# Routing weights by broadcast DMA, and two matmuls in plain fp32, in a fused transformer layer

**Trace summary.** How to read it: one execution, slowest core, us unless ns; L and a number is a source line. 1 busy time by engine, 2 the same in 40 slices (tenths; PEclk the granted TensorE clock), 3 DMA queues, 4 the chain that set the end, 5 groups by cost and what they waited for, 6 DMA issues and landing times.

```text
span 792.9 us, 10965 instructions
## 1 busy us (share of the span) xinstructions
PE 660.0 (83%) x3016; PEld 449.4 (57%) x3016; DVE 632.4 (80%) x1669; ACT 396.1 (50%) x697; POOL 400.3 (50%) x381
## 2 busy tenths in 40 slices
PE   4567669798997899787997899888898899799896
PEld 3445446565664666565665566565565666566564
DVE  5985866888888898889888798789987897778453
ACT  2513534564455735565455635556456633464452
POOL 2613443556455654557455655466554543454443
PEclk9656858999999999999999899999999999999898
DMA  7100010000110002000020002000020002000100
GB/s 212 53 1 0 28 54 1 0 2 14 39 54 0 0 13 93 0 0 13 32 61 0 0 13 93 0 0 6 8 67 1 2 14 67 1 0 14 40 3 25
DMA packets 29692, 20.27 MB, mean 26 GB/s; under 512 B 2288, under 2 KB 27824, under 8 KB 29664
## 3 DMA queue, kind: packets, MB, share of 16 engines
q1 hardware_dynamic: 29664, 19.93, 8.2%
HBM read 11.54 MB, written 4.19 MB: 20 GB/s over the span
## 4 chain that ended last, share of the span: by engine, by line
DVE 31%; PE 28%; issue 20%; ACT 9%; POOL 9%; DVEq 1%; DMA 1%; POOLq 0%; SPq 0%; ACTq 0%
DVE un L919 5%; DVE ghi L1009 4%; POOL hid_l L839 4%; DVE glo L1012 4%; ACT u L610 3%; PE psR L342 2%; PE psY L313 2%; DVE gu L1106 2%; PE psA L313 2%; POOL rstd_x L795 2%; PE psA L315 2%; PE psA L314 2%; PE psB L313 2%; DVE st_h L908 2%; PE psB L315 2%
## 5 line engine op out<-in xcount | busy, mean ns | idle before, releaser
L839 POOL TENSOR_TENSOR hid_l<-hid,hid_h 128x512 fp32r<-128x512 f32 x144 | 186.1, 1292 | 255.4 <-ACT hid_h L696 254.7
L689 ACT ACTIVATE g<-psA 128x512 f32<-128x512 f32 x128 | 75.6, 591 | 105.3 <-PE psA L315 104.7
L1106 DVE TENSOR_TENSOR gu<-psB,g 128x512 f32<-128x512 f32 x128 | 87.5, 684 | 50.1 <-ACT g L689 30.3
L696 ACT ACTIVATE hid_h<-hid 128x512 fp32r<-128x512 f32 x144 | 90.3, 627 | 69.8 <-DVE hid L1115 58.5
L1115 DVE TENSOR_TENSOR hid<-psC,gu 128x512 f32<-128x512 f32 x128 | 87.7, 685 | 7.1 <-PE psC L491 4.6
L313 PE MATMUL psY<-hid_h,w_h 128*128 128x512 f32 x144 | 71.5, 496 | 7.8 <-POOL hid_l L839 7.5
L1009 DVE CAST ghi<-gf 128x512 fp32r<-128x512 f32 x64 | 47.3, 739 | 26.1 <-ACT gf L660 26.0
L1012 DVE TENSOR_TENSOR glo<-gf,ghi 128x512 fp32r<-128x512 f32 x56 | 61.7, 1102 | 1.9
L313 PE MATMUL psA<-h_h,w_h 128*128 128x512 f32 x128 | 57.7, 451 | 0.8 <-ACT g L689 0.5
L491 PE MATMUL psC<-combT,sel 48*128 48x512 bf16 x128 | 50.0, 391 | 9.6 <-DVE hid L1115 7.1
L314 PE MATMUL psY<-hid_h,w_l 128*128 128x512 f32 x144 | 57.7, 400 | 0.0
(11 more groups left out here) (219 smaller groups left out, 1604.8 us busy)
## 6 DMA issues: line engine op xcount, KB each, us to landing
xa<-in_x SPq DMA_DIRECT2D x16, 256.0 KB, 3.3
xb<-in_x SPq DMA_DIRECT2D x16, 256.0 KB, 4.2
Xo<-X SPq DMA_DIRECT2D x8, 512.0 KB, 3.1
out<-o SPq DMA_DIRECT2D x16, 256.0 KB, 2.3
X<-in_w1T SPq DMA_DIRECT2D x1, 512.0 KB, 5.5
Xo<-in_w3T SPq DMA_DIRECT2D x1, 512.0 KB, 6.3
h2T<-in_w2T SPq DMA_DIRECT2D x1, 512.0 KB, 6.4
xg<-in_wmod SPq DMA_DIRECT2D x1, 384.0 KB, 3.2
```

Of the source, the lines that this page charges most:

```text
L689: act.activation(g[:, n % 2, :], psA[:, :], ACT.Silu).then_inc(silu_done, 1)
L696: act.activation(hid_h[rows, n % 3, :], hid[rows, n % 3, :], ACT.Copy).then_inc(hid_hi, 1)
L839: pool.tensor_tensor(hid_l[:, n % 3, :], hid[:, n % 3, :], hid_h[:, n % 3, :].bitcast(F32), ALU.subtract).then_inc(hid_lo, 1)
L1106: dve.tensor_tensor(gu[:, n % 2, :], psB[:, :], g[:, n % 2, :], ALU.mult).then_inc(gu_ready, 1)
```

**Timings so far.**

- time, median of 3 runs (lowest, highest): 795.94 us (794.77, 800.62)
- the profiled execution: its time, its span: 794.66 us, 792.9 us
- busy: TensorE (PE), VectorE (DVE), GpSimd (POOL), ScalarE (ACT): 660.0, 632.4, 400.3, 396.1 us
- idle of DVE before `gu`, of POOL before `hid_l`: 50.1, 255.4 us
- chain that ended last: DVE, PE, issue, ACT, POOL: 31, 28, 20, 9, 9% of the span
- DMA: 20.27 MB, 8.2% of 16 engines' span
- mean granted clock of TensorE: 0.933 of full speed

**Reference program.**

```python
x = L0_attn_x                                            # (8, 1024, 128)
h = _layernorm(x) * (1 + ca) + sa
x = x + ga * _L0_attn_ref(h, ...)                        # causal linear attention, then the MLP:
    h = jax.nn.gelu(_linear(h, f1_w, f1_b), approximate=False)
    x = x + _linear(h, f2_w, f2_b)
h = _layernorm(x) * (1 + cb) + sb
x = x + gb * _L0_ffn_ref(h, ...)                         # the experts:
    scores = sigmoid(xf @ gate_w.T)                      # 2 of 4 groups, then 4 of 16 experts per token
    comb = zeros((T, E)).at[arange(T)[:, None], idx].add(weights)
    h = silu(einsum('td,eid->tei', xf, w1)) * einsum('td,eid->tei', xf, w3)
    y = einsum('tei,edi,te->td', h, w2, comb)            # comb: routing weight per token and expert
    z = silu(xf @ ws1.T) * (xf @ ws3.T) @ ws2.T
```

**Modification.** The spreading matmul with `sel` and the three bfloat16 parts of the routing weights go. Instead VectorE writes the weights once in fp32 in the order (q, half, unit, tile), one transpose turns them, ScalarE copies them out, and they go to device memory, from where DMA broadcasts each row to 64 partitions (`cb`, 4.2 MB a step, in rows of 2 and of 6 units). GpSimd multiplies `hid` by `cb` (`c_weigh`) where it made the rest `hid_l` before. The down matmul of the experts and the second MLP matmul (`f2`) take unsplit fp32 operands, so that the splits of `hid` and of the gelu's result go, with one of the two VectorE multiplies per unit. Routing and what leads to it stand one slot or more earlier.

```diff
+        combT = sb("combT", [P, P])
+        cb = sb("cb", [P, 2, UNITS, W])
...
         hid = sb("hid", [P, 3, W])
-        hid_h = sb("hid_h", [P, 3, W], F32R)
-        hid_l = sb("hid_l", [P, 3, W], F32R)
+        hidc = sb("hidc", [P, 3, W])
...
+
+            def store_out(c, q):
+                stand_alone(sp, out_ready, 2 * c + q + 1)
+                sp.dma_start(rows_of(out_v, q, c), o[:, q, :, :]).then_inc(stored[q], 16)
+
+            def load_comb(c, s):
+
+                stand_alone(sp, combT_ready, s + 1)
+                sp.dma_start(a["comb_rows"], combT[:, :]).then_inc(comb_out, 16)
+                stand_alone(sp, comb_out, 16 * s + 16)
+                for q in range(2):
+                    if c is not None:
+                        stand_alone(sp, hidc_ready, 2 * UNITS * c + UNITS * q + UNITS)
+                    for part, units in enumerate((slice(0, FIRST), slice(FIRST, UNITS))):
+                        for half in range(2):
+                            rows = slice(F * half, F * half + F)
+                            cols = slice(units.start * W, units.stop * W)
+                            sp.dma_start(cb[rows, q, units, :].rearrange("p u t -> p (u t)"),
+                                         a["comb_units"][q, half, cols].partition_broadcast(F)).then_inc(cb_in[q][part], 16)
...
                 if c is not None:
-                    for q in range(2):
-                        stand_alone(sp, out_ready, 2 * c + q + 1)
-                        sp.dma_start(rows_of(out_v, q, c), o[:, q, :, :]).then_inc(stored[q], 16)
+                    store_out(c, 0)
+                if s is not None:
+                    load_comb(c, s)
+                if c is not None:
+                    store_out(c, 1)
                 if s is not None:
...
-                pe.wait_ge(g_hi, 2 * FC * s + i + 1)
-                wait_glo(pe, s, i)
-                product(psR[:, q, :], f2_h[:, j, :], f2_l[:, j, :], ghi[:, i % 3, :], glo[:, i % 3, :],
-                        start=(j == 0), stop=(j == FC - 1)).then_inc(f2_ps, 1)
+                pe.wait_ge(gelu_done, 2 * FC * s + i + 1)
+                pe.matmul(psR[:, q, :], f2[:, j, :], gf[:, i % GF, :], start=(j == 0), stop=(j == FC - 1)).then_inc(f2_ps, 1)
...
-            def a_parts(s):
-                stand_alone(pe, parts_ready, s + 1)
-                wb = psR[:, 1, :].bitcast(BF16)
-                for k in range(8):
-                    last = pe.transpose(wb[0:3 * E, k * P:(k + 1) * P], parts[:, k, :], ident_b[:, :])
-                last.then_inc(parts_ps, 1)
+            def a_combT(s):
+                stand_alone(pe, comb_ready, s + 1)
+                pe.transpose(psR[:, 1, 0:P], comb[:, :, :, :, :].rearrange("p q h u t -> p (q h u t)"), ident[:, :]).then_inc(combT_ps, 1)
...
                 q, uu = n // ALLU, n % ALLU
-                pe.wait_ge(hid_hi, 2 * ALLU * c + n + 1)
-                pe.wait_ge(hid_lo, 2 * ALLU * c + n + 1)
+                if uu < UNITS:
+                    pe.wait_ge(hidc_ready, 2 * UNITS * c + UNITS * q + uu + 1)
...
                     pe.wait_ge(out_ready, 2 * c)
-                rows = slice(0, P) if uu < UNITS else slice(F, P)
-                product(psY[:, :], w2_h[rows, uu, :], w2_l[rows, uu, :], hid_h[rows, n % 3, :], hid_l[rows, n % 3, :],
-                        start=(uu == 0), stop=(uu == UNITS)).then_inc(w2_ps, 1)
+                if uu < UNITS:
+                    w, x = w2[:, uu, :], hidc[:, n % 3, :]
+                else:
+                    w, x = w2[F:P, uu, :], hsh[F:P, :]
+                pe.matmul(psY[:, :], w, x, start=(uu == 0), stop=(uu == UNITS)).then_inc(w2_ps, 1)
...
-                    if c is not None and 1 <= n < 2 * ALLU and not mlp:
-                        c_comb(c, n)
...
-                    c_comb(s, 0)
+                    if s is not None and n == 16:
+                        a_combT(s)
...
                 act.wait_ge(f1_ps, 2 * FC * s + i + 1)
-                if i >= 2:
-                    act.wait_ge(g_hi, 2 * FC * s + i - 1)
-                    wait_glo(act, s, i - 2)
-                act.activation(gf[:, i % 2, :], (psA, psB)[i % 2][:, :], ACT.Gelu,
+                if i >= GF:
+                    act.wait_ge(f2_ps, 2 * FC * s + i - GF + 1)
+                act.activation(gf[:, i % GF, :], (psA, psB)[i % 2][:, :], ACT.Gelu,
...
             def a_combT(s):
-                act.wait_ge(parts_ps, s + 1)
-                act.activation(combT[:, :], psR[0:3 * E, 1, :].bitcast(BF16), ACT.Copy).then_inc(combT_ready, 1)
+                act.wait_ge(combT_ps, s + 1)
+                if not (isinstance(s, int) and s == 0):
+                    act.wait_ge(comb_out, 16 * s)
+                act.activation(combT[:, :], psR[:, 1, 0:P], ACT.Copy).then_inc(combT_ready, 1)
...
-            def c_hi(c, n):
-                act.wait_ge(hid_ready, 2 * ALLU * c + n + 1)
-                rows = slice(0, P) if n % ALLU < UNITS else slice(F, P)
-                act.activation(hid_h[rows, n % 3, :], hid[rows, n % 3, :], ACT.Copy).then_inc(hid_hi, 1)
-
...
                             c_silu(c, n)
-                        if c is not None and 1 <= n <= 2 * ALLU and not hi_first and n != 5:
-                            c_hi(c, n - 1)
                     if p is not None and n == 0:
                         p_norm(p, 0)
...
-            def c_lo(c, n):
-
-                pool.wait_ge(hid_hi, 2 * ALLU * c + n + 1)
-                pool.tensor_tensor(hid_l[:, n % 3, :], hid[:, n % 3, :], hid_h[:, n % 3, :].bitcast(F32),
-                                   ALU.subtract).then_inc(hid_lo, 1)
+            def c_weigh(c, n):
+
+                q, uu = n // ALLU, n % ALLU
+                if uu == UNITS:
+                    return
+                if uu in (0, FIRST):
+                    pool.wait_ge(cb_in[q][uu > 0], 32 * c + 32)
+                pool.wait_ge(hid_ready, 2 * ALLU * c + n + 1)
+                pool.wait_ge(w2_ps, W2_BASE + 2 * ALLU * c + n - 2)
+                pool.tensor_tensor(hidc[:, n % 3, :], hid[:, n % 3, :], cb[:, q, uu, :], ALU.mult).then_inc(hidc_ready, 1)
 
...
-            def a_ghi(s, i):
-                dve.wait_ge(gelu_done, 2 * FC * s + i + 1)
-                dve.tensor_copy(ghi[:, i % 3, :], gf[:, i % 2, :]).then_inc(g_hi, 1)
-                if i not in GLO_POOL:
-                    dve.wait_ge(g_hi, 2 * FC * s + i + 1)
-                    dve.tensor_tensor(glo[:, i % 3, :], gf[:, i % 2, :], ghi[:, i % 3, :].bitcast(F32),
-                                      ALU.subtract).then_inc(g_lo_dve, 1)
 
...
-                    last = dve.tensor_tensor(parts[:, :, 2 * E:3 * E], rest[:, :, :], parts[:, :, E:2 * E], ALU.subtract)
-                    last.then_inc(parts_ready, 1)
+                    for q, half in ((0, 0), (0, 1), (1, 0), (1, 1)):
+                        tiles = slice(q * TILES, (q + 1) * TILES)
+                        last = dve.scalar_tensor_tensor(out=comb[:, q, half, :, :].rearrange("p u t -> p t u"),
+                                                        in0=marked[:, tiles, half:E:2], scalar=CHOSEN / 2,
+                                                        in1=score[:, tiles, half:E:2], op0=ALU.is_ge, op1=ALU.mult)
+                    last.then_inc(comb_ready, 1)
                     return
                 last.then_inc(route, 1)
...
                 q, uu = n // ALLU, n % ALLU
                 dve.wait_ge(silu_done, 2 * ALLU * c + n + 1)
                 if uu == UNITS:
-                    dve.tensor_tensor(hid[F:P, n % 3, :], psC[F:P, :], g[F:P, n % 2, :], ALU.mult).then_inc(hid_ready, 1)
+                    if q:
+                        dve.wait_ge(w2_ps, W2_BASE + 2 * ALLU * c + ALLU)
+                    dve.tensor_tensor(hsh[F:P, :], psC[F:P, :], g[F:P, n % 2, :], ALU.mult).then_inc(hid_ready, 1)
                     return
                 i = 2 * UNITS * c + UNITS * q + uu + 1
                 dve.wait_ge(w3_ps, i)
-                dve.tensor_tensor(gu[:, n % 2, :], psB[:, :], g[:, n % 2, :], ALU.mult).then_inc(gu_ready, 1)
-
-            def c_hidden(c, n):
-                q, uu = n // ALLU, n % ALLU
-                if uu == UNITS:
-                    return
-                i = 2 * UNITS * c + UNITS * q + uu + 1
-                dve.wait_ge(gu_ready, i)
-                dve.wait_ge(comb_ps, i)
-                dve.tensor_tensor(hid[:, n % 3, :], psC[:, :], gu[:, n % 2, :], ALU.mult).then_inc(hid_ready, 1)
+                if n >= 3:
+                    dve.wait_ge(hidc_ready, 2 * UNITS * c + n - 2 - (n - 3 >= UNITS))
+                elif n == 0 and not (isinstance(c, int) and c == 0):
+                    dve.wait_ge(hidc_ready, 2 * UNITS * c - 1)
+                dve.tensor_tensor(hid[:, n % 3, :], psB[:, :], g[:, n % 2, :], ALU.mult).then_inc(hid_ready, 1)
 
...
-            route_slots = {13: (0, 3), 14: (3, 6), 15: (6, 9), 16: (9, 11), 17: (11, 14)}
+
+
```

(127 more changed lines are left out.)

38 lines of the change are left out of this document (6 added, 32 removed).

**After the run.** The kernel now needs 6.4% more time.

The changed kernel takes 848.17 us (median of 4 runs, 843.12 to 853.14) against 796.47 us before: a ratio of 1.064 (95% interval 1.056 to 1.072). It is 52 us slower where 54 us faster was forecast. Its profiled execution spans 841.0 us.

What follows compares the result with a forecast made beforehand. TensorE (busy 77 of 89 us a step) and VectorE (75) bound the kernel in turn, clearest in the MLP stage. Saving 7.3 us in seven full steps, 51, plus some 3 in first step and setup, gives 742 us; 8 in 10 between 712 and 780.

Steps and rivals of the forecast that it cites:

- The step that failed: At the loop step's end: 4.2 MB broadcast takes 25 us, done 13 us into the next, before x tiles needed near 25.
- The rival that was named: Broadcasts at half rate hold x loads some 40 us into the step; VectorE stalls 10 to 15 us; slower overall 0.09.
- The sum: Per full step: about 5.3 us saved in the MLP stage, 1 in the other units, 1 of smaller waits; 7.3 together.
- The MLP stage: First f1 product to the next unit: 20.6 us, of it 7 waits; to hold 15.3 of matmuls, about 5.3 saved.
- The rounding pair: VectorE work in the MLP stage, second half 1.1 us, said to stand before every f2; the change removes it.
- The arithmetic half: Plain fp32 f2 and down products: about 5.3 us saved in the MLP stage, 3.7 lost on 17 down products, per step.
- smaller waits: Less work on VectorE, ScalarE and a swapped GpSimd operation: an estimated 1 us saved per full step.
- The broadcast half: In the units outside the MLP stage the spreading matmul goes: 15 x 0.32 = 4.8 us saved per step.

**Why the prediction was wrong.**

The forecast was 742 us, from 796; measured were 848. The main cause is none of the work that was added or moved: **VectorE stood still at each of the loop's four jumps back, 15 us each, 60.2 us in all, because the shorter program had shifted its loop to a place where the head has to be fetched again, and because the broadcast filled the DMA engines that fetch it.** With 40 one-column memsets put ahead of VectorE's program, and nothing else changed, the breaks were gone and the kernel took 774.2 us: 74 us less. The 14 us beyond the breaks fit what follows them, though no run takes them apart: at one jump TensorE waited 15.28 us and then worked at a granted clock of 0.66 from 434 to 443 us (0.63 us a matmul, 0.39 later).

The two conditions were shown apart. With the broadcast cut to a quarter and the program untouched, the breaks at a jump shrank from 8.6 and 6.5 us to 2.5 and 2.0, and the kernel took 804.4 us; the DMA engines' share during the first break was 1.04 before and 0.38 then. And the kernel before, given 200 memsets ahead, broke off at its four jumps too, 2.5 us each, without any broadcast.

The Trainium skill has this on its page "Runtime: NRT & Kernel Launch", section "Instruction fetch mechanics": the instruction store is refilled in blocks of 256 instructions, and a taken branch whose target lies outside the current two blocks forces a fetch before the engine can go on. The traces agree in what was fetched: with a block beginning at the 320th instruction, where the second break lies, the changed loop (from the 313th, 277 long) lies in three such blocks and, 40 places further on, in two; the 323 instructions of the loop before lie in two as they were and in three after the shift by 200. On the size of a piece they differ: the instruction packets are 8 KB, four at each jump, and in the run of 200 memsets VectorE paused before the 64th and the 192nd instruction, 128 apart. In pieces of 128 from those borders the two loops that were fetched lie across four and the others across three, which fits the runs as well; they do not tell the two apart. With the broadcast in flight the two breaks were 15 us a jump.

Of queues the page "DMA: Bandwidth & Descriptors" of the Trainium skill says, under "Queues, rings and completion order", that each DMA engine takes turns between its queues a whole packet at a time. The breaks of 8.6 us with the broadcast and 2.5 us without it agree in direction; no run here shows the packets' turns.

Point by point:

- **The step that failed: "New is 4.2 MB of broadcast per step ... done 13 us into the next, ahead of the x tiles".** The broadcast was weighed only against the transfers behind it. That much held roughly: the DMA engines were full for some 22 us (412 to 434; 25 were forecast, from 12 us before the jump, where it was 6), the x tiles were asked for at 435.5 and wanted at 459, and VectorE never waited for them in the loop. The rival that was named, x loads held up to 820 us, did not happen either. What was missing is a second user of the same DMA engines, the instruction fetch, and that a change of an engine's instruction count moves its loop.
- **The sum left out the earlier place of routing.** With routing and its layer norm put back one slot, on top of the 40 memsets, the kernel took 736.2 us, 38 less. At the earlier place TensorE met the layer norm unready right after another wait, and its clock stood at 0.62 to 0.79 of full over 16 us of each of six steps (the second to the seventh), against 0.89 in five and 1.00 in one at the later place. From the layer norm's transposes to the end of the gate it took 8.6 us in one step instead of 5.0, in another 10.1 instead of 6.7.
- **The MLP stage was right**: 15.8 us measured, 15.3 forecast, 20.6 before. An fp32 product of 512 columns took 0.86 us (f1 and f2 follow each other every 1.55 us, 0.69 of it f1), 0.92 was assumed. The rounding pair did not stand on VectorE before every f2, as the prediction read it, but before seven of eight (56 of 64 in the run).
- **The arithmetic half was mis-sized.** Of its parts the sum had 5.3 us won in the stage, 3.7 lost on the down products and 1 of smaller waits: 2.6 a step. The fp32 matmuls alone, with everything else as before, brought 5.6 a step (751.0 us). The stage gave 5.4 of it there (15.2 us), as forecast, and at 0.86 us a product the 17 down products should cost 2.7. By difference near 3 us a step came from elsewhere; waits between units that went with VectorE's, ScalarE's and GpSimd's work are the likely source, which no run isolates.
- **The broadcast half was sized too high**: 4.8 us a step for the spreading matmuls. With the loop and routing both in place, it took the kernel from 751.0 to 736.2, 1.9 a step.

So the terms of the sum add up to about what was forecast (736 against 742) once two things that were not in it are taken out: 74 us of the loop's place and 38 us of routing's. That they do is luck: the one half brought 3 us a step more than forecast, the other 3 less. How the 38 divide between the clock and the waits for `hid` was not separated. An estimate from the two profiled executions, 774.8 us at a mean granted clock of 0.894 and 732.8 us at 0.927: at full clock they would be 693 and 679 us, so that at most some 29 of their 42 us go with the clock.

**What to carry to other kernels.**

In this kernel a break marked "issue" at the loop's first instruction, at every jump, together with instruction packets in the DMA view of that stretch, was an instruction fetch and not a data wait; look for the same signs in any kernel with a loop. Any edit that changes how many instructions an engine has ahead of its loop or in it can switch this on or off: before judging an edit, compare the jumps of both traces, and shift the program by a few dozen cheap instructions as a control. Keep large transfers away from the jump (a quarter of the broadcast cut the breaks from 15.0 to 4.5 us a jump), and judge a change of slot by the clock behind the wait too, not by the wait's length.

**What the runs showed of the hardware.**

- A fetch at a jump cost VectorE 2.5 us at the head with the DMA engines at a share of 0.37 or 0.38, and 8.6 us with the broadcast in flight (share 1.04 during the break); four instruction packets of 8 KB came in at each.
- Where the loop lay decided whether it happened: a shift by 40 instructions took it away, a shift by 200 brought it to the kernel that had none. The break that was expected 37 instructions behind that kernel's head did not come; VectorE took 6 us to get there, and whether that is why was not tested.
- In a run of 200 memsets at the head of its program VectorE paused 0.39 and 0.33 us before the 64th and the 192nd instruction.
- A wait of 2.46 us with one of 0.82 us and a single product ahead of it left TensorE at the lower of its two clock levels, 1.2 GHz (0.63 us a matmul), for so long that the granted clock was 0.62 to 0.79 over 16 us in each of six steps. One of 2.05 to 2.08 us by itself lowered it too in five of six steps, but for less (0.89 over 16 us), and in one not at all (0.39 us a matmul, 1.00).
- Not tried: the broadcast in smaller packets, from another queue, or begun after the jump.
